# Fewer pages in the main expert path, the first halves of the middle network made one block earlier, and general paths as short loops

**Profiler page.** How to read it: one execution, slowest core, us unless ns; L and a number is a source line. 1 busy time by engine, 2 the same in 40 slices (tenths; PEclk the granted TensorE clock), 3 DMA queues, 4 the chain that set the end, 5 groups by cost and what they waited for, 6 DMA issues and landing times. The chain is left out here.

```text
span 457.8 us, 8496 instructions
## 1 busy us (share of the span) xinstructions
PE 348.2 (76%) x2621; PEld 228.6 (50%) x2621; DVE 315.1 (69%) x796; ACT 251.8 (55%) x476; POOL 91.2 (20%) x130
## 2 busy tenths in 40 slices
PE   0233689999989899999949999993777740699970
PEld 0122457666656566666525555552445320587740
DVE  5897795569797968675016877756598663499860
ACT  1175769687777677665016657433874400487740
POOL 6600000000000000000000000002026564077776
PEclk9999999999999999999997999995697765599995
DMA  6850000791919162200006997000002121872222
GB/s 214 271 37 0 2 1 0 187 82 53 294 53 293 54 205 95 79 5 0 1 6 137 186 190 92 0 1 2 2 1 71 58 94 63 280 260 90 105 105 92
DMA packets 54705, 43.03 MB, mean 94 GB/s; under 512 B 24693, under 2 KB 48875, under 8 KB 54664
## 3 DMA queue, kind: packets, MB, share of 16 engines
q1 hardware_dynamic: 50712, 32.35, 30.4%
q0 software_dynamic: 3952, 10.17, 6.4%
HBM read 19.74 MB, written 20.14 MB: 87 GB/s over the span
## 5 line engine op out<-in xcount | busy, mean ns | idle before, releaser
L295 PE MATMUL h_ps<-at,xhl 128*128 (+1 forms) x800 | 147.5, 333 | 0.3 <-ACT at L336 0.2
L336 ACT ACTIVATE at<-build_ps 128x500 f32 (+1 forms) x160 | 103.5, 729 | 49.9 <-PE build_ps L288 49.7
L295 PEld LDWEIGHTS h_ps<-at,xhl 128*128 (+1 forms) x800 | 75.2, 98 | 48.5 <-ACT at L336 0.9
L254 DVE TENSOR_TENSOR zoh<-iota,z 128x1008 f16<-128x1008 f16 x80 | 54.4, 680 | 31.8 <-PE build_ps L288 31.6
L288 PE MATMUL build_ps<-zoh,soh 128*128 128x126 f16 x640 | 53.8, 231 | 19.6 <-DVE soh L254 18.3
L288 PEld LDWEIGHTS build_ps<-zoh,soh 128*128 128x128 f16 x640 | 45.6, 104 | 31.8 <-DVE soh L254 21.5
L254 DVE TENSOR_TENSOR soh<-iota,slo 128x1024 f16<-128x1024 f16 x80 | 54.8, 685 | 0.0
L1323 POOL MEMSET four<- 128x128 f16 x1 | 0.2, 204 | 227.0 <-POOLq L931 227.0
L999 PE MATMUL up_ps<-hs,w1s 128*128 128x400 f16 x192 | 36.2, 349 | 6.5 <-DVE hs L1084 6.5
L1012 PE MATMUL down_ps<-hids,w2s 128*128 128x400 f16 x192 | 33.6, 332 | 0.0
L1055 ACT ACTIVATE hid<-up_ps,b 128x400 f32<-128x400 f32 x32 | 19.0, 594 | 23.0 <-PE up_ps L999 23.0
(11 more groups left out here) (222 smaller groups left out, 574.7 us busy)
## 6 DMA issues: line engine op xcount, KB each, us to landing
by_expert<-xs SPq DMA_DIRECT2D x8, 903.0 KB, 8.1
xs<-in_L_ffn_W_dram SPq DMA_DIRECT2D x8, 512.0 KB, 5.6
halves<-xs SPq DMA_DIRECT2D x16, 256.0 KB, 4.5
xs<-by_expert SPq DMA_DIRECT2D x12, 259.0 KB, 5.1
xt<-in_x_dram SPq DMA_DIRECT2D x4, 640.0 KB, 4.5
yT<-by_expert SPq DMA_DIRECT2D x8, 259.0 KB, 4.6
ew<-halves SPq DMA_DIRECT2D x2, 1024.0 KB, 15.4
ew<-xs SPq DMA_DIRECT2D x1, 2048.0 KB, 20.0
```

The lines of the kernel that those rows point to most:

```text
L254: dve.tensor_tensor(to[:, u].rearrange("p b (i two) -> p b i two", two=2), iota16[:, 0:n].rearrange("p (i two) -> p i two", two=2).unsquee ...
L295: last = pe_.matmul(self.h_ps[:, g % 2, k, 0:GN], xhl[:, bass.ds(t, 1), part, k * P:(k + 1) * P].rearrange("p a b -> p (a b)"), self.at[:, ...
L336: act_.activation(to.rearrange("p t (b r) -> p b t r", r=W), fr.rearrange("p b (t r) -> p b t r", r=W), ACT.Copy).then_inc(self.s_at, 1)
```

**Timings so far.**

- median of 3 runs: 464.24 us (463.10 to 464.67)
- profiled execution: 462.68 us
- its span, first to last instruction: 457.8 us
- mean granted TensorE clock: 0.917
- PE, DVE, ACT, POOL busy: 348.2, 315.1, 251.8, 91.2 us
- last part of the program by its chain of waits: POOL out_dram L1333, 27.9% of the chain from 385 us on

**Reference program.**

```python
# x: 3125 x 256, src and dst: 50000, dst sorted
f = layernorm(x)
h = (1 + eps) * f + segment_sum(f[src], dst, 3125)
h = relu(h @ W1 + b1) @ W2 + b2                 # 256 -> 512 -> 256
x = x + (h - mean(h, 0)) * rsqrt(var(h, 0) + 1e-5) * gamma + beta
f = layernorm(x)
e = argmax(f @ router_w.T + router_b)           # 32 experts, one per token
t = relu(f @ eW1[e] + eb1[e])                   # 256 -> 64
x = x + relu(t @ eW2[e] + eb2[e])               # 64 -> 256
```

**Modification.** The main path runs 36 pages in 18 pairs in place of 40 in 20. The first group's high and low float16 halves for the middle network are made at the end of the aggregation block, in a part of a buffer that is free there, and the middle network's first up projection reads them from there. In the expert stage the first down projection stands ahead of the second up projection on TensorE, and ScalarE and VectorE take their first relu and add sooner in their order. The general paths for edges and pages become loops of one step at a time in place of unrolled, double-buffered code, and semaphores are cleared in runs of neighbours.

```diff
+    def clear(sems):
+
+        nums = sorted(s.num for s in sems)
+        while nums:
+            n = next(i for i in range(1, len(nums) + 1) if i == len(nums) or nums[i] != nums[0] + i)
+            nc.all_engine_barrier(sems_to_clear=range(nums[0], nums[0] + n))
+            nums = nums[n:]
+
...
+        hs_first = xs[:].rearrange("p t d -> p (t d)")[:, 0:KD * GN].bitcast(F16)\
+            .rearrange("p (b k n) -> p b k n", b=2, k=KD)
+        assert KD * GN <= GUARD
...
+        def high_first(act):
+            return act_.activation(hs_first[:, 0], hT[:, :, 0:GN], ACT.Copy, scale=HSCALE)
+
+        def low_first(vec):
+            return dve.scalar_tensor_tensor(out=hs_first[:, 1], in0=hT[:, :, 0:GN], scalar=HSCALE,
+                                            in1=hs_first[:, 0], op0=ALU.mult, op1=ALU.subtract)
+
...
 
                 if wait:
                     vec.wait_ge(self.s_built, step - 1)
+                self.onehots_of(step, u)
+
+            def onehots_of(self, step, u):
+
                 for to, n, vals in ((self.zoh, ZP, z2), (self.soh, P, slo2)):
...
+                act.wait_ge(one.s_h, KD)
+                act.wait_ge(s_halved, len(CUTS))
+                high_first(act).then_inc(s_first, 1)
                 act.wait_ge(s_totalled, 1)
                 act.reg_load(edges_seen[ENG.Activation], total[0:1, 0:1])
...
                 vec.wait_ge(s_totalled, 1)
                 vec.reg_load(edges_seen[ENG.DVE], total[0:1, 0:1])
+                vec.wait_ge(s_first, 1)
+                low_first(vec)
                 one.add(vec, GROUPS - 2)
                 one.add(vec, GROUPS - 1)
...
-                            again.add(vec, GROUPS - 2)
-                            again.add(vec, GROUPS - 1)
+
+                            for s in (again.s_built, again.s_at, again.s_ax, again.s_h):
+                                dve.memset(skipped[:], 0.0).then_inc(s, 1)
+                            with vec.Fori(0, GROUPS) as g:
+                                with vec.Fori(0, STEPS) as i:
+                                    vec.wait_ge(again.s_built, g * STEPS + i + 1)
+                                    again.onehots_of(g * STEPS + i, 0)
+                                vec.wait_ge(again.s_ax, g + 2)
+                                for k in range(KD):
+                                    cols = hT[:, k, bass.ds(g * GN, GN)]
+                                    dve.scalar_tensor_tensor(out=cols, in0=again.h_ps[:, 0, k, 0:GN],
+                                                             scalar=1.0 / XSCALE, in1=cols, op0=ALU.mult,
+                                                             op1=ALU.add).then_inc(again.s_h, 1)
 
                         @block.tensor
...
-                            for g in range(GROUPS + 1):
-                                again.tensor_group(pe, g)
+                            with pe.Fori(0, GROUPS) as g:
+                                with pe.Fori(0, STEPS) as i:
+                                    pe.wait_ge(again.s_oh, (g * STEPS + i + 1) * 2)
+                                    pe.wait_ge(again.s_at, (g * STEPS + i) * 2 + 1)
+                                    again.build_of(0)
+                                pe.wait_ge(again.s_at, (g + 1) * (2 * STEPS) + 1)
+                                pe.wait_ge(again.s_h, g * KD + 1)
+                                again.sums(0, 0, True, False)
+                                with pe.Fori(1, T - 1) as t:
+                                    again.sums(0, t, False, False)
+                                again.sums(0, T - 1, False, True).then_inc(again.s_ax, 1)
...
-                    pe.wait_ge(s_hlo, g + 1)
+                def up(g, u, wait, first=False):
+                    if not first:
+                        pe.wait_ge(s_hlo, g)
                     for m in range(KH):
                         if wait:
                             pe.wait_ge(s_relu, (g - 1) * KH + m + 1)
                         for k in range(KD):
                             for i, (a, b) in enumerate(PRODUCTS):
                                 last = pe_.matmul(up_ps[:, m, 0:GN], w1s[:, a, k, m * P:(m + 1) * P],
-                                                  hs[:, u, b, k, :], start=(k == 0 and i == 0),
+                                                  hs_first[:, b, k, :] if first else hs[:, u, b, k, :],
+                                                  start=(k == 0 and i == 0),
                                                   stop=(k == KD - 1 and i == 2))
                         last.then_inc(s_up, 1)
 
...
-                up(0, 0, False)
+                up(0, 0, False, True)
                 up(1, 1, True)
...
-                high(0, 0, False)
                 high(1, 1, False)
                 relu(0, 0, False)
-                high(2, 0, True)
+                high(2, 0, False)
...
                 def low(g, u):
-                    vec.wait_ge(s_hhi, g + 1)
+                    vec.wait_ge(s_hhi, g)
                     dve.scalar_tensor_tensor(out=hs[:, u, 1], in0=hT[:, :, bass.ds(g * GN, GN)], scalar=HSCALE,
                                              in1=hs[:, u, 0], op0=ALU.mult, op1=ALU.subtract).then_inc(s_hlo, 1)
+                    range_of(g)
+
+                def range_of(g):
                     for k in range(KD):
                         dve.bn_stats(hst[:, bass.ds(g * KD + k, 1), :].rearrange("p a b -> p (a b)"),
...
-                low(0, 0)
                 low(1, 1)
+                range_of(0)
                 low_hid(0, 0)
...
-        FIRST = ceil_div(NE, SLOTS) * SLOTS + SLOTS
+        FIRST = NE + NE // 8
         assert CHUNKS % SLOTS == 0 and FIRST < CHUNKS and FIRST % 4 == 0
         PAIRS = FIRST // 2
...
-                for j in range(PAIRS):
+                turn(2)
+                es_ = experts_of(0)
+                down(0, es_)
+                up(1)
+                for j in range(1, PAIRS):
                     if j + 2 < PAIRS:
...
+                normalise(3)
+                relu(0)
+                high(2)
+                hidden(1)
+                for j in range(1, PAIRS):
                     if j + 3 < PAIRS:
...
+                    if j == 0:
+                        add(0)
...
-                    add(j)
+                    if j > 0:
+                        add(j)
...
+        def run_pages(ctx):
...
-                for s in s_st:
-                    pool.wait_ge(s, 16 * RC)
+                        out, bass.IndirectOffsetOnAxis(ap=ids[:, 0:1], axis=0), og[:], None
+                    ).then_inc(s_free, 16)
+
+                pool.wait_ge(s_dk, 2)
+                with pool.Fori(0, CHUNKS - 1) as c:
+                    store()
+                    pool.wait_ge(s_dk, (c + 2) * 2)
+                store()
+                pool.wait_ge(s_free, 16 * CHUNKS)
...
         with nc.If_cmp(pages_used, FIRST, "IS_GT"):
             nc.all_engine_barrier()
             with ExitStack() as ctx:
-                run_pages(0, CHUNKS, "_again", ctx)
+                run_pages(ctx)
```

More of the change, by code:

```diff
@@ L286, in build, with build_of @@
                     pe.wait_ge(self.s_at, 2 * step - 2)
+                self.build_of(u)
+            def build_of(self, u):
                 for b in range(BPS):
@@ L332, in keep, with keep_of @@
                 act.wait_ge(self.s_built, g * STEPS + 2 * i + u + 1)
+                self.keep_of(g % 2, (2 * i + u) * BPS * W, u)
+            def keep_of(self, buf, col, u):
                 for q in range(2):
-                    to = self.at[:, g % 2, :, bass.ds((2 * i + u) * BPS * W + q * QUAD * W, QUAD * W)]
+                    to = self.at[:, buf, :, bass.ds(col + q * QUAD * W, QUAD * W)]
                     fr = self.build_ps[:, u, q, 0:QUAD * ZP].rearrange("p (b z) -> p b z", z=ZP)[:, :, 0:Z]
@@ L429, in gnn_moe_kernel @@
             s_zeroed = sem("pages_zeroed", ctx)
+            s_first = sem("first_high_ready", ctx)
             block = ctx.enter_context(nc.Block(no_gpsimd_drain=True))
@@ L831, in gnn_moe_kernel @@
                 s_self = sem("self_kept_again", ctx)
+                s_edges = sem("edge_numbers_set", ctx)
                 block = ctx.enter_context(nc.Block(no_gpsimd_drain=True))
@@ L852, in _ @@
                     pool_.iota(edge_id[:], [[0, 1]], base=0, channel_multiplier=1,
-                               allow_small_or_imprecise_dtypes=True)
+                               allow_small_or_imprecise_dtypes=True).then_inc(s_edges, 1)
+                    pool.wait_ge(s_edges, 1)
             s_rows = nc.alloc_semaphore("rows_gathered_g")
@@ L891, in _ @@
                             link(dve.tensor_tensor(counted[:], edge_id[:], skipped[:], ALU.is_ge))
-                    for s in (s_rowsf, s_turned, s_dve):
-                        nc.all_engine_barrier(sems_to_clear=s)
+                    clear((s_rowsf, s_turned, s_dve))
                 with ExitStack() as ctx:
@@ L900, in _ @@
                         def _(vec):
```

(198 more changed lines are left out.)

**Effect.** The edit saved 3.0% of the run time.

The changed kernel takes 450.33 us (448.01 to 451.04, four runs) against 463.67 us (462.65 to 464.67): a ratio of 0.9704, 95% interval 0.9661 to 0.9746. The profiled execution takes 450.15 us with a span of 448.6 us.

What follows compares the result with a forecast made beforehand. The prediction took TensorE's start of the middle network and GpSimd's page stores as the path to the end: 1.95 + 5.0 + 0.9 = 7.9 us less, from 464.24 to 456.3 us, range 452.5 to 459.5.

Steps and rivals of the forecast that it cites:

- shorter skipped code: At the branches past the general paths: could shorten them; no row prices it, so it only widens the range downwards.
- block end and branch: Between aggregation and middle network: the 3.4 us from the end of the adds to ScalarE's start at 238.45, left unchanged.
- Halves made one block earlier: Border of aggregation and middle network: TensorE starts when ScalarE did, 240.40 - 238.45 = 1.95 us less.
- an earlier start goes through: Middle network: TensorE is nearly always busy from 240.40 us, so the 1.95 us earlier start carries on.
- Four pages fewer: Page stage: GpSimd's store issue alone sets its end; four stores fewer at 1.26 us are 5.0 us less.
- The first down projection moved up: Expert stage on TensorE: starts near 397.8 in place of 399.28, some 1.4 us sooner; counted as 0.9 us.
- The prediction's way to a slower kernel: Page stage: if inputs fill 37 to 40 pages, 56 pages go one by one, about 1,000 us; chance of slower 0.09.

**Why the prediction fell short.**

The kernel became 13.3 us faster where 7.9 were forecast. By the traces of the kernel before and after, 5.1 us come from four page stores fewer, 4.5 us from an earlier start of the middle network (2.6 from shorter skipped code, 1.9 from the first group's float16 halves made earlier), 3.3 us from less time beyond the span, and 2.5 us from TensorE's clock; an aggregation that ended 2.9 us later stands against them.

**The main cause of what was missed: the length of the skipped general paths.** These paths lie behind branches and are not run on these inputs. The step that failed: the prediction left the 3.4 us from the last adds of the aggregation to the first work of the middle network as they were, as "block end and branch", and put shorter skipped code at nothing in its sum, as something that no row prices. It is worth 2.6 us there and 3.3 us beyond the span, behind the last branch. At the border, ScalarE started 3.41 us after the adds before and 0.83 us after them in the changed kernel. The kernel before with nothing but the short general paths took 457.07 us for 464.23, with ScalarE at 0.82 us and the time beyond the span at 1.55 to 1.60 us for 4.98 to 5.43. The changed kernel with the path for edges unrolled again took 455.65 us for 450.33, with TensorE at 3.94 us for 0.85. With 217 more skipped instructions for ScalarE alone at this branch, ScalarE came at 4.23 us and TensorE still at 0.84. With only the path for pages unrolled again, the time beyond the span went back to 4.44 to 5.25 us; the total rose by just 0.9 us, as the spans of these runs came out shorter, so the 3.3 us are read from the time beyond the span and not from that total. The profile before held a trace of both: the first ScalarE row of the middle network waited on "issue", that is on nothing recorded, and the profiled time stood 4.88 us above its own span.

The Trainium skill, Runtime: NRT & Kernel Launch, section Instruction fetch mechanics, says that an engine fetches its code page after page in sequence, and that a taken branch to a target outside the pages at hand stalls until the target page is fetched by DMA. What the traces show at the first branch fits it. In five of them, a first burst of three or four packets on DMA queue 14, of the kind "instruction", begins 1.1 to 1.7 us after the last adds. With short paths, in the changed kernel and in the kernel before with only the paths shortened, ScalarE is at work before that burst, 0.83 and 0.82 us after the adds. With a long path, in the kernel before, with the path for edges unrolled again and with ScalarE's path lengthened, it starts only behind the burst, at 3.41, 4.10 and 4.23 us. For which engine a packet is, the traces do not say, so the fetch as the cause of the wait is not shown. The count of such packets over a whole run does not settle it either: 15 in the changed kernel, and 17 with 40 pages and the same skipped code.

**Halves made one block earlier: right.** The forecast was 1.95 us, ScalarE's and VectorE's steps ahead of the first up projection. Measured: with short paths but the halves in their old place TensorE starts 2.77 us after the adds, in the changed kernel 0.85 us after them, 1.92 us less.

**TensorE's clock: missed.** The prediction counted the middle network as a stretch of fixed length that only starts sooner ("an earlier start goes through"). The start does go through, but the stretch got shorter as well. Its matmuls ran at half the clock for over 4 us before, after TensorE had idled 6.46 us; with 1.94 us of idling the clock stayed up, and the middle network from its first matmul to the batch statistics took 67.71 us in place of 70.20. Neither part of the change has these 2.5 us alone: short paths with 3.87 us of idling took 69.38 us, early halves behind the long path with 5.04 us of idling 69.28 us.

**Four pages fewer: right.** Forecast 5.0 us, from four stores of 1.26 us that GpSimd issues without a pause at the end; the page stage, from the first normalisation of a page to the last store, became 5.08 us shorter, and with 40 pages put back it took 62.05 us, as before (62.08).

**The first down projection moved up: wrong in its sum.** I took 0.9 us for it, out of a lead of 1.4 us, on the ground that the second pair of pages comes no sooner and the stores then pause. But that pair then sets when the stores go on, and the pause takes the whole lead: with 40 pages in the new order the first store stood 8.61 us after the first normalisation and 9.38 in the old order, the second pair's first store 12.38 and 12.40. The page stage took 62.05 us in the new order, 62.08 and 62.45 us in two traces of the old one, so the term is zero within some 0.4 us.

**No overflow.** The prediction's way to a slower kernel was more than 36 used pages, which would run the general path for pages. That branch was not taken: the stores stop at 36.

The loss that stands against these gains was in no step of the prediction: the aggregation ended at 237.91 us in the changed kernel, 2.87 us later than before. In the trace TensorE's clock falls to half for some microseconds near 68 us (0.50 from 68 to 70 us), which it does not in the profile before. This is more than one execution's chance: the dip stands in all four traces with early halves and the path for edges as loops, where the aggregation ends at 237.28 to 237.91 us, and in none of the three others (the kernel before, the kernel before with short paths, the changed kernel with the path for edges unrolled), where it ends at 234.84 to 236.44. What sets it is not shown. So the parts, 4.5 + 2.5 + 5.1 + 3.3 = 15.4 us, are more than the 13.3 us measured.

**What to carry to other kernels.**

A fallback that never runs was not free here: its length counted at the branch that skips it. So where it rarely runs, write it as a loop, and look for idle time put down to "issue" behind each branch, and for time between the profiled execution and its span. A pause of TensorE ahead of a dense stage is priced by the clock in the windows after it as well as by its own length. A step that is moved ahead at the head of a queue helps the end only if the second item comes sooner too.

**What the hardware showed that was not expected.**

- A skipped path of 57 ScalarE and 133 TensorE instructions let both start 0.83 to 0.85 us after the adds; with 267 and 1259 they started 4.10 and 3.94 us after them.
- The end of the program has such a price too: 1.54 to 1.63 us beyond the span with short page paths, 3.39 to 3.51 with GpSimd's part made 140 instructions longer, 4.44 to 5.25 with every engine's unrolled.
- After 1.94 us of idling TensorE's granted clock stayed at 1.00. After 3.87 us it was still 1.00 during the pause, and fell to 0.50 within the first 2 us of work behind it. After 6.46 us it had fallen to 0.50 before the work began.
